# Last expert stage on two sets of PSUM banks, last sum and store by tile, constant products between two layers, and a new issue order

**Profiler page.** One profiled execution on the slowest core, in us unless ns is written; L12 is line 12 of the kernel. 1 busy time (PEld: TensorE's weight loads), 2 busy tenths in 40 slices (PEclk: granted clock), 3 DMA queues, 4 the chain that ended last, 5 costly groups with the idle time before them and its releaser, 6 DMA issues.

```text
span 244.2 us, 6486 instructions; the slowest of 8 cores (240.8 to 244.2 us)
## 1 busy us (share of the span) xinstructions
PE 223.2 (91%) x2463; PEld 173.2 (71%) x2463; DVE 181.9 (74%) x538; ACT 148.6 (61%) x256; POOL 135.0 (55%) x148
## 2 busy tenths in 40 slices
PE   6887999999498889899999999998999999999992
PEld 2345966878376668669899899645774587989892
DVE  1487877888648887887868977997649977887763
ACT  3347356999946856465665565368722699855551
POOL 2142633998946637549765651356801098666453
PEclk9999999999959999999999999999979999999999
DMA  6996796000000005000000000000000000000000
GB/s 138 277 359 202 198 320 246 0 4 0 1 3 0 0 0 171 7 0 3 1 4 3 0 3 0 3 3 1 3 0 3 0 3 4 3 4 21 3 0 24
DMA packets 7022, 12.28 MB, mean 50 GB/s; under 512 B 2256, under 2 KB 5072, under 8 KB 6480
## 3 DMA queue, kind: packets, MB, share of 16 engines
q1 hardware_dynamic: 6128, 10.48, 13.4%
q10 hardware_dynamic: 864, 1.40, 2.3%
HBM read 11.61 MB, written 0.26 MB: 49 GB/s over the span
## 4 chain that ended last, share of the span: by engine, by line
PE 69%; DVE 12%; ACT 9%; issue 5%; DVEq 2%; POOL 2%; ACTq 0%; POOLq 0%
PE set L1390 24%; PE bO L1443 13%; PE set L1327 5%; PE set L1465 3%; PE set L1557 2%; PE set L1553 2%; PE bT L1662 2%; PE set L1578 2%; PE set L1319 2%; ACT work_mem L813 2%; PE set L1524 2%; PE set L1513 2%; DVEq L921 1%; ACT xn L790 1%; DVE work_mem L1093 1%
## 5 line engine op out<-in xcount | busy, mean ns | idle before, releaser
L663 POOL TENSOR_TENSOR work_mem<-work_mem 128x512 f16<-128x512 f32 (+1 forms) x60 | 67.7, 1136 | 48.3 <-ACT work_mem L822 48.2
L813 ACT ACTIVATE work_mem<-set 128x512 f32<-128x512 f32 (+1 forms) x60 | 34.7, 579 | 30.7 <-PE set L1390 28.9
L822 ACT ACTIVATE work_mem<-work_mem 128x512 f16<-128x512 f32 (+1 forms) x60 | 36.5, 611 | 17.5 <-DVE work_mem L1093 9.8
L1093 DVE TENSOR_TENSOR work_mem<-work_mem,set 128x512 f32<-128x512 f32 (+1 forms) x53 | 35.5, 669 | 12.2 <-PE set L1390 10.5
L1443 PE MATMUL bO<-w2F1hi,work_mem 128*128 128x128 f16 x288 | 27.9, 219 | 1.7 <-DVE x L1141 1.7
L728 POOL TENSOR_TENSOR seq_mem<-work_mem,seq_mem 128x1024 f16<-128x1024 f32 x8 | 17.1, 2132 | 12.2 <-ACT seq_mem L903 11.5
L1443 PEld LDWEIGHTS bO<-w2F1hi,work_mem 128*128 128x128 f16 x288 | 20.0, 98 | 3.2 <-DVE x L1141 2.3
L1141 DVE SCALAR_TENSOR_TENSOR x<-bO,rgate,x 128x128 f32<-128x128 f32 x64 | 19.3, 343 | 2.9 <-PE bO L1443 2.8
L631 POOL TENSOR_TENSOR rstd<-vpe,neghalf 128x2 f32<-128x2 f32 x12 | 8.5, 709 | 21.6 <-DVE vpe L981 21.4
L1112 DVE TENSOR_TENSOR work_mem<-work_mem,set 128x512 f32<-128x512 f32 (+1 forms) x24 | 15.4, 641 | 3.9 <-PE set L1425 2.6
L790 ACT ACTIVATE xn<-x,shift,rstd 128x128 f32<-128x128 f32 x24 | 10.5, 484 | 10.2 <-DVE shift L995 10.2
(11 more groups left out here) (263 smaller groups left out, 580.0 us busy)
## 6 DMA issues: line engine op xcount, KB each, us to landing
conv_mem<-convw_dram SPq DMA_DIRECT2D x1, 2304.0 KB, 16.3
stage_mem<-w1g_dram SPq DMA_DIRECT2D x1, 1152.0 KB, 7.9
stage_mem<-w1u_dram SPq DMA_DIRECT2D x1, 1152.0 KB, 10.8
stage_mem<-w_dram SPq DMA_DIRECT2D x1, 1152.0 KB, 13.6
conv_mem<-spreadm_dram SPq DMA_DIRECT2D x1, 512.0 KB, 3.9
stage_mem<-w1g_dram SPq DMA_DIRECT2D x1, 448.0 KB, 9.1
stage_mem<-w_dram ACTq DMA_DIRECT2D x1, 448.0 KB, 11.0
stage_mem<-w1u_dram SPq DMA_DIRECT2D x1, 448.0 KB, 11.2
```

The lines of the kernel that those rows point to most:

```text
L663: pool.tensor_tensor(ehh[1][:, g % HHDEEP, 0:w], eh[:, g % HDEEP, 0:w], ehh[0][:, g % HHDEEP, 0:w], ALU.subtract)\
L813: act.activation(eact[:, g % 2, 0:st.width], gate_bank[:, 0:st.width], func, scale=scale).then_inc(S["e_act_ready"], 1)
L822: act.activation(ehh[0][:, g % HHDEEP, 0:w], eh[:, g % HDEEP, 0:w], ACT.Copy).then_inc(S["e_hhi_ready"], 1)
L1093: return dve.tensor_tensor(dst, act_of(g), up, ALU.mult)
```

**Starting point.**

| what | before |
|---|---|
| time, median of 3 runs | 246.23 us (246.16 to 247.09) |
| profiled execution, its time | 246.18 us |
| its span on the slowest core (core 4) | 244.2 us |
| spans of the eight cores | 240.8 to 244.2 us |
| mean granted TensorE clock of the cores | 0.978 to 0.986 |
| busy share, slowest core: PE, DVE, ACT, POOL | 91%, 74%, 61%, 55% |
| share of the chain that ended last: PE, DVE, ACT, POOL | 69%, 12%, 9%, 2% |
| one activation of 128x512, ACT (L813) | 579 ns |
| one product with up, 128x512, DVE (L1093) | 669 ns |
| one high part of 128x512, ACT (L822) | 611 ns |
| one low part of 128x512, POOL (L663) | 1136 ns |
| one gated addition of 128x128, DVE (L1141) | 343 ns |

**Reference program.**

```python
x = x + 0.5 * L0_ffn(layernorm(x))    # F0: 16 experts, width 88, top 2
x = x + L0_attn(layernorm(x))         # M: state-space mixer with a convolution over 4 taps
x = x + 0.5 * L0_ffn(layernorm(x))    # F0
x = x + 0.5 * L1_ffn(layernorm(x))    # F1: 8 routed experts of width 256, and a shared one
x = x + L1_attn(layernorm(x))         # A: 16 heads of 8, causal
x = x + 0.5 * L1_ffn(layernorm(x))    # F1
# an expert of F1 (F0 alike):
out = out + gate[..., e:e + 1] * ((silu(x @ Wg.T) * (x @ Wu.T)) @ Wd.T)
```

**Modification.** The last stage, from step `TAIL` on (the last layer of the second sequence, 9 steps), gives every other step the four banks that the attention has left. The last step's down product is split by token tile into two banks, its low part moves from GpSimd to VectorE, each of its tiles is added for itself, and the second sequence is stored in two transfers. A new track `idle_mid` puts 20 constant products of 512 columns between slots 59 and 72, into the gate bank; `IDLE_EARLY` and `IDLE_LATE` get other counts and slots. One low part of the attention goes from VectorE to GpSimd (`DVE_PLO`). All numbers of `AT` are new, mostly by under 1 (three of its rows are shown).

```diff
+        last_low_ready, last_down_ready, last_row_added = sem("last_low_ready"), sem("last_down_ready"), sem("last_row_added")
...
+        tail_banks = [sets[0][:, 0:512], sets[0][:, 512:1024], sets[1][:, 0:512], sets[1][:, 512:1024]]
+        TAIL, LAST = min(g for g, st in enumerate(STEPS) if st.stage == len(STAGES) - 1), len(STEPS) - 1
...
-            "mxc": [45.93, 67.97],
-            "hnT": [63.18, 85.06],
-            "my": [65.6, 86.82],
+            "mxc": [45.3, 67.43],
+            "hnT": [62.64, 84.52],
+            "my": [65.05, 86.27],
...
-        DVE_PLO = [q * NU + n for q in range(NSEQ) for n in (2, 5)]
+        DVE_PLO = [2, 5, 11]
         DVE_PHI = [1, 4]
 
-        IDLE_EARLY = [(8.098, 4), (9.643, 3), (11.843, 7), (14.258, 7)]
-        IDLE_LATE = [(153.858, 2), (157.808, 4), (160.398, 3), (162.498, 1), (163.283, 4), (165.898, 1), (171.868, 2), (176.213, 4),
-                     (178.558, 3), (180.308, 4), (182.768, 2)]
+        IDLE_MID = [(59.553, 12), (62.643, 4), (67.433, 3), (71.758, 1)]
+        IDLE_EARLY = [(8.603, 4), (10.148, 3), (12.348, 6), (14.483, 10)]
+        IDLE_LATE = [(152.998, 2), (157.608, 2), (159.538, 3), (161.638, 3), (164.618, 5), (175.353, 4), (177.698, 3), (179.448, 4),
+                     (181.908, 2)]
         BY_TANH = [10, 11, 42, 43, 44, 45, 46]
...
         def wait_up_bank(eng, g):
 
+            if g == TAIL:
+                return
+            g = reader(g)
             if g:
...
+        def turn(g):
+
+            return g >= TAIL and (g - TAIL) % 2 == 0
+
+        def gate_of(g):
+            return tail_banks[0] if turn(g) else gate_bank
+
+        def up_of(g):
+            return tail_banks[1] if turn(g) else up_bank
+
+        def down_of(g, t):
+            if g == LAST and t:
+                return tail_banks[3][:, 0:P]
+            return (tail_banks[2] if turn(g) else down_half)[:, t * P:(t + 1) * P]
+
+        def reader(g):
+
+            return g - 1 if g > TAIL else g
+
         def wait_gate_bank(eng, g):
-
+            if g == TAIL:
+                return
+            g = reader(g)
...
-            for q in range(NSEQ):
-                sp.wait_ge(S["e_added"], (NSEQ + q + 1) * PER_STAGE["F1"])
-                sp.dma_start(y_dram[:, q], x[:, q * ST:(q + 1) * ST, :]).then_inc(out_stored, 16)
-            sp.wait_ge(out_stored, 16 * NSEQ)
+            sp.wait_ge(S["e_added"], (NSEQ + 1) * PER_STAGE["F1"])
+            sp.dma_start(y_dram[:, 0], x[:, 0:ST, :]).then_inc(out_stored, 16)
+            sp.wait_ge(last_row_added, 1)
+            sp.dma_start(y_dram[:, 1, 0:1], x[:, ST:ST + 1, :]).then_inc(out_stored, 16)
+            sp.wait_ge(S["e_added"], (NSEQ + 2) * PER_STAGE["F1"])
+            sp.dma_start(y_dram[:, 1, 1:ST], x[:, ST + 1:NT, :]).then_inc(out_stored, 16)
+            sp.wait_ge(out_stored, 16 * 3)
...
-                for g, st in enumerate(STEPS):
+                for g, st in enumerate(STEPS[:LAST]):
...
+            def last_low():
+
+                yield AT["hlo"][LAST]
+                w = STEPS[LAST].width
+                dve.wait_ge(S["e_hhi_ready"], LAST + 1)
+                dve.tensor_tensor(ehh[1][:, LAST % HHDEEP, 0:w], eh[:, LAST % HDEEP, 0:w], ehh[0][:, LAST % HHDEEP, 0:w], ALU.subtract)\
+                   .then_inc(last_low_ready, 1)
+
...
-                    dve.wait_ge(S["e_down_ready"], g + 1)
+                    if g == LAST:
+                        dve.wait_ge(last_down_ready, 1)
+                    else:
+                        dve.wait_ge(S["e_down_ready"], g + 1)
                     if f1_steps(g):
                         dve.wait_ge(S["e_added"], f1_steps(g))
                     if e == E1:
                         rows = x[:, q * ST:(q + 1) * ST, :]
-                        dve.scalar_tensor_tensor(rows, down_half[:, 0:SEQ].rearrange("p (t d) -> p t d", d=P), 0.5 / WSCALE ** 2, rows, ALU.mult, ALU.add)\
+                        dve.scalar_tensor_tensor(rows, (tail_banks[2] if turn(g) else down_half)[:, 0:SEQ].rearrange("p (t d) -> p t d", d=P), 0.5 / WSCALE ** 2, rows, ALU.mult, ALU.add)\
                            .then_inc(S["e_added"], 1)
                         continue
                     if e == 0:
                         dve.wait_ge(S["e_weights"], st.stage + 1)
                     for t in range(ST):
                         row = x[:, q * ST + t, :]
-                        ins = dve.scalar_tensor_tensor(row, down_half[:, t * P:(t + 1) * P], rgate[:, st.stage, t, e:e + 1], row, ALU.mult, ALU.add)
+                        if g == LAST and t:
+                            dve.wait_ge(S["e_down_ready"], g + 1)
+                        ins = dve.scalar_tensor_tensor(row, down_of(g, t), rgate[:, st.stage, t, e:e + 1], row, ALU.mult, ALU.add)
                         if t:
                             ins.then_inc(S["e_added"], 1)
+                        elif g == LAST:
+                            ins.then_inc(last_row_added, 1)
...
+            def idle_mid():
+
+                for at, n in IDLE_MID:
+                    yield at
+                    pe.wait_ge(attn_loaded, ALL_ATTN)
+                    wait_gate_bank(pe, NSEQ * PER_STAGE["F0"])
+                    for _ in range(n):
+                        nc.tensor.matmul(gate_bank, identb[:, :], maskq[:, :], start=True, stop=True)
 
...
-                    expert_in(g, "w1g", gate_bank, "e_a_ready")
+                    expert_in(g, "w1g", gate_of(g), "e_a_ready")
...
-                    expert_in(g, "w1u", up_bank, "e_u_ready")
+                    expert_in(g, "w1u", up_of(g), "e_u_ready")
...
+                    if g == LAST:
+                        last_down(st)
+                        continue
...
-                                ins = nc.tensor.matmul(down_half[:, t * P:(t + 1) * P], ehh[p][:, g % HHDEEP, half * SEQ + t * P:half * SEQ + (t + 1) * P],
+                                ins = nc.tensor.matmul(down_of(g, t), ehh[p][:, g % HHDEEP, half * SEQ + t * P:half * SEQ + (t + 1) * P],
...
+            def last_down(st):
+
+                def part(t, n):
+                    p, r = PASSES[n]
+                    for half, tile in enumerate(st.tiles):
+                        ins = nc.tensor.matmul(down_of(LAST, t), ehh[p][:, LAST % HHDEEP, half * SEQ + t * P:half * SEQ + (t + 1) * P],
+                                               W["w2", st.kind][r][:, tile * P:(tile + 1) * P], start=n == 0 and half == 0,
+                                               stop=n == 2 and half == len(st.tiles) - 1, skip_group_check=True)
+                    return ins
+
+                for n in range(2):
+                    for t in range(ST):
+                        part(t, n)
+                pe.wait_ge(last_low_ready, 1)
+                part(0, 2).then_inc(last_down_ready, 1)
+                part(1, 2).then_inc(S["e_down_ready"], 1)
 
             def tile_of(part, q, t, k):
...
```

More of the change, by code:

```diff
@@ L346, in build @@
         AT = {
[L347 to L374, removed]
[9 rows of a table removed]
-            "act": [10.53, 15.22, 19.9, 21.65, 24.16, 25.81, 37.97, 39.97, 41.77, 44.53, 51.61, 55.26, 78.79, 81.76, 84.94, 88.6, 90.14,
[11 rows of a table removed]
-            "hhi": [20.39, 21.12, 22.53, 24.65, 28.71, 34.32, 40.46, 42.26, 49.7, 54.73, 57.3, 58.32, 84.41, 86.66, 87.78, 91.46, 93.61,
[3 rows of a table removed]
@@ L400, in build @@
-            "hlo": [21.06, 22.18, 23.31, 25.43, 29.39, 34.79, 41.14, 43.86, 52.69, 55.98, 57.98, 59.1, 85.09, 87.34, 90.22, 92.14, 95.14,
[3 rows of a table removed]
-            "down": [22.39, 24.59, 25.8, 26.46, 33.53, 36.75, 43.15, 57.43, 58.09, 58.74, 59.4, 60.06, 85.94, 90.8, 92.08, 94.71, 96.03,
[3 rows of a table removed]
-            "fsum": [37.31, 60.94, 97.96, 113.51],
-            "v": {10: 52.26, 11: 55.68, 42: 186.7, 43: 190.27, 44: 192.99, 45: 197.14, 46: 200.55},
-            "gate": {24: 115.58, 25: 117.5, 26: 119.34, 27: 121.57, 28: 123.84, 29: 125.53, 30: 127.66, 31: 129.75, 32: 132.74, 33: 135.01,
[3 rows of a table removed]
@@ L414, in build @@
-            "mbias": [52.01, 73.41],
-            "mdt": [43.81, 66.51],
-            "dts": [44.2, 66.9],
-            "mpow": [44.98, 67.39],
-            "mexp": [46.85, 69.08],
-            "dts2": [48.38, 70.61],
-            "mbc": [44.62, 66.66],
-            "bcc": [46.49, 68.19],
-            "bcv": [47.0, 68.87],
-            "mxc": [45.93, 67.97],
-            "xcb": [48.77, 70.95],
-            "xv": [49.51, 71.69],
-            "mcum": [49.21, 71.8],
-            "ed": [50.23, 72.4],
@@ L428, in build @@
-            "mg": [49.93, 72.3],
-            "gm": [51.57, 73.48],
-            "goff": [52.1, 73.95],
-            "trid": [49.87, 50.94, 71.28, 72.34],
-            "seg": [51.09, 52.83, 73.76, 74.62],
-            "decay": [52.28, 54.24, 74.84, 75.7],
-            "mt": [53.61, 54.89, 75.94, 76.55],
-            "mu2": [53.69, 76.14],
-            "gelu": [55.53, 77.02],
-            "myd": [55.63, 77.29],
```

(149 more changed lines are left out.)

**After the run.** Change in run time: -1.0%.

| what | before | after |
|---|---|---|
| time, median of 5 runs | 246.16 us (245.88 to 247.09) | 243.47 us (243.14 to 244.76) |
| ratio after / before | | 0.9898, 95% interval 0.9876 to 0.9920 |
| profiled execution: its time, its span | 246.18, 244.2 us | 244.76, 242.9 us |
| spans of the eight cores | 240.8 to 244.2 us | 238.2 to 242.9 us |
| mean granted clock, per core | 0.978 to 0.986 | 0.976 to 0.999 |

The change saves 2.7 us, 1.0%. The granted clock in 40 slices, from the page of before (slowest core, core 4) and the page of after (slowest core, core 0): it no longer falls in the middle, and reads 7, 5 and 8 tenths in three slices of the attention.

What follows compares the result with a forecast made beforehand. TensorE, busy 91% of the span, was taken to bound the kernel. 246.2 - 2.4 (middle) - 1.5 (end) - 0.3 (start of last layer) = 242.0 us; it said 242.3 us, between 240.5 and 244.6 us.

Steps and rivals of the forecast that it cites:

- The middle: Between mixer and second expert layer: constant products hold the clock, returning half of 6 us less new waits, 2.4 us.
- The fillers: In the middle's 2.62 us gap: twelve constant products of about 0.21 us, 2.6 us together, delay next to nothing.
- The end: Last two expert steps: alternating banks remove waits of 0.73 and 0.71 us; the end comes 1.4 to 1.6 us sooner.
- the start of the last layer: As the last layer starts: smaller stalls give about 0.3 us.
- the closing matmuls: In the chain behind the last up product: four matmuls before the two additions, reckoned at 0.2 us.
- The new order elsewhere: Outside the middle and the end: the new order counts for zero.
- The low clock in the attention: Second clock stretch, 0.74 from 176 to 182 us: left in, as its fillers are only moved.
- the prediction's own way to the other side: Moved late fillers cost 3 us of attention clock, middle still falls on some core: 247.4 us; slower overall 0.04.

**Why the prediction held, and which of its steps failed.**

The kernel took 243.47 us, 1.2 us above the predicted 242.3 us and inside its range. The main cause of the 2.7 us saved is the granted TensorE clock in the middle. In the kernel before TensorE waited 2.6 us for the mixer's normalised values and soon after 0.8 us for the next rows, and at or behind them every core had 3.4 to 6.8 us at half clock. Of the 20 constant products twelve fill the first wait and four the second, and no core falls there any more. Added alone to the kernel before they took it from 246.03 to 243.28 us; taking them out of the changed kernel brought it from 243.47 back to 246.21 us. The Trainium skill, in "TensorE: Matmul & The Clock Gate", Part 1: The HAM clock gate, says that the gate's ratio takes two values, half and full. The trace agrees: every stretch of reduced clock in the profiled executions reads 0.50, and 67 to 73 us read 0.50 before and 1.00 after.

Point by point:

- The middle was to give 2.4 us, half of 6 us at half clock less some new waits. Right: with the products alone the stretch from the second mixer to the attention fell from 75.0 to 72.8 us, and the time by 2.75 us (95% interval 2.0 to 3.2 us). Some 0.5 us of that came from the attention, where nothing was changed and the clock fell on one core instead of three in the profiled executions.
- The fillers were to delay next to nothing. Right: with the products alone, twelve of them ahead of it, the instruction that had waited started 2.88 us behind the start of the last down product's last pair of matmuls; in the kernel before, without any, it was 2.89 us (core 4 of both).
- The end was to give 1.5 us and the start of the last layer 0.3 us. Right as a sum: on every core the last layer of the second sequence took 22.7 us instead of 24.3 us up to the start of the last addition, and the stretch before it was 0.26 us shorter where the attention's order was the old one. The time shows it only in part: in a kernel with the middle's products and the attention put back it was 241.70 us with the old last stage and 240.24 us with the new one, but put into the kernel before by itself the new last stage took 245.59 us against 246.03 us, no clear difference. The terms were off. Behind the last up product the prediction added up product, high part, low part, closing matmuls and additions to 2.8 us; it took 3.45 us (237.26 to 240.71 us on core 0). The term that was missing is VectorE's other work: it ends the low part at 239.47 us, runs the two additions of the step before up to 239.99 us, and starts the last additions only at 240.10 us, 0.63 us behind the low part instead of the 0.2 us reckoned for the closing matmuls, which were done by 239.93 us. The rest are gaps of up to 0.14 us between the engines. Before, the same piece took 4.4 us (237.45 to 241.89 us on core 4), so that it saved 1.0 us; the other 0.6 us came earlier in the stage.
- The new order elsewhere was to count for zero. Wrong twice, in opposite directions. Ahead of the attention it gains: 243.28 us with the products alone, 241.70 us with that part of the order (and of the early constant products) too. In the attention it loses: with the old order, the old fillers and one low part back on VectorE there, the kernel took 240.24 us, 3.2 us less than the change.
- The low clock in the attention was to stay as it was, its fillers being only moved. Wrong: in the profiled executions half clock there rose from 1.7 us per core, on three cores, to 5.1 us, on seven; and over all executions the cores' mean clock was 0.990 in the changed kernel against 0.997 with the attention put back. This is what the prediction's own way to the other side described, a clock that falls more in the attention; about half of the 3 us that it named came true, while its other half, a middle that still falls, did not.

By times, each step measured: 246.1, less 2.8 (the middle's products), less 1.6 (order ahead of the attention), less 1.5 (last stage) is 240.2 us, plus 3.2 (order and fillers in the attention) is 243.5 us. The prediction landed near the mark partly by luck: a gain of 1.6 us and a loss of 3.2 us that it did not see partly cancelled.

Of the 3.2 us, about 1.8 us show on cores whose clock never falls: TensorE waits 1.1 us instead of 0.7 us for the low part of the attention's values and 0.7 us anew for a low part of the probabilities, and the last layer of the second sequence starts 29.8 us instead of 28.8 us behind that of the first. The other 1.4 us are the remainder and go with the half clock: cores with 3.4 us of it in the attention take 1.2 to 1.7 us more than cores without. With only the old fillers in the new order the time was 242.62 us, so the fillers carry roughly 0.85 us of the 3.2 us. Which of the moved pieces lets the clock fall, and why the same program falls on one core and not on another, stays open; it was not tried.

**What to carry to other kernels.**

Read the granted clock of every core by stretch as well as the waits: filling a wait of 2.6 us with constant products left the wait as long as it was, but kept the clock up behind it, which gave 2.2 us, and the 20 products alone were worth as much as the whole change. When a chain is added up for a prediction, count what else its engines must run in between: here two additions of VectorE that were left out of the sum. A new order for a whole kernel is several changes; put it back stretch by stretch, since here one stretch gained 1.6 us and another lost 3.2 us. When the metric is the slowest of eight cores and clock falls differ from core to core, a gain that every core shows in its trace (1.6 us here) may not show in the time: with clock falls in the middle on every core 0.4 us of it did, within the noise, and 1.5 us without them.

**What the runs showed of the hardware.**

In the changed kernel the clock fell in the attention although TensorE never waited longer than 1.1 us there. Core 2 of the changed kernel has waits of 1.1, 0.2, 0.3 and 0.7 us between 163.8 and 175.1 us, is busy 2.82 us of the 4 us from 172 to 176 us, and reads 0.57 from 176 us on:

```profile
core 2: us, PE busy (x) PEld busy (x) DVE busy (x) ACT busy (x) POOL busy (x), PEclk, DMA share, GB/s
...
164.00:168.00 4.00, 2.99 (x42) 1.74 (x44) 3.48 (x7) 3.85 (x7) 2.13 (x1) 1.00 0.00 0
168.00:172.00 4.00, 3.95 (x87) 3.25 (x87) 2.49 (x3) 1.68 (x3) 3.72 (x2) 1.00 0.01 4
172.00:176.00 4.00, 2.82 (x76) 2.37 (x73) 2.75 (x5) 2.10 (x4) 0.54 (x1) 1.00 0.00 0
176.00:180.00 4.00, 4.00 (x24) 3.12 (x22) 1.09 (x5) 1.06 (x2) 0.00 (x0) 0.57 0.01 4
```

Core 3, with the same program and the same waits, kept 1.00 from 140 to 200 us. Between executions of one kernel, too, other cores were low: over five runs of the changed kernel a core's mean clock lay anywhere from 0.976 to 0.999, and its span went with it on the mean, 242.9 us at 0.976, 241.1 us around 0.986, 240.0 us around 0.993 and 238.6 us near 1. With the old order, where TensorE waits 0.7 us and not 1.1 and 0.7 us, one to four of eight cores fell in a profiled execution instead of seven. That the waits are the reason is not shown, as fillers and order were changed with them.
